# A graph layer on one core: edge statistics, scatters, picks, quotients and weight scaling put elsewhere in the order of work

### What is the reference?

```python
h = jnp.maximum(_layernorm(x), 0.0)
msg = relu(h[src]) + 1e-7
alpha = segment_softmax(msg * t, dst, N)
agg = segment_sum(msg * alpha, dst, N)
out = agg + h
z = relu(((out @ W1 + b1) - bn_mean) * rsqrt(bn_var + 1e-5) * bn_gamma + bn_beta)
z = z @ W2 + b2
return x + (h + z)
```

### What was edited?

Seven things move. VectorE's statistics of the edge rows go from slots 11 and 12 to slots 3 and 5, and GpSimd's norm of them from between the two output halves to ahead of both. The scatters of sorted edges are split: 12 ahead of group 2's outputs, 8 after its last two output scatters. The 20 picks go five by five into groups 3 to 6. The quotient steps of the tail begin in the first product's first step, and SyncE loads their operands in halves, with the bias rows of each half of a group between. The destinations come into three buffers that are loaded during the weight work, and are copied one for a slot. ScalarE in place of VectorE scales W2. The last `x_low` slot of the tail is 12 and not 11.

```diff
-    TAIL_SLOT = (0, 1, 4, 7, 9, 11)
-
-    QUOTIENT_STEP = ((), (), (), (), (), (), (0,), (1,), (2, 3), (4, 5), (6, 7), (8, 9))
-    QUOTIENT_SLOT = ((10,), (11,), (), (12,), (13,), (14, 15), (16, 17), (18,), (19,), (20, 21), (22, 23), (), (), ())
+    TAIL_SLOT = (0, 1, 4, 7, 9, 12)
+
+
+    QUOTIENT_STEP = ((), (0, 1), (2,), (3, 4), (5,), (6,), (7,), (8, 9), (10,), (11,), (), ())
+    QUOTIENT_SLOT = ((), (), (), (12, 13), (), (14, 15), (16, 17), (), (18, 19), (), (20, 21), (22, 23), (), ())
+    FIRST_STEP = ((), (), (), (), (), (), (0,), (1,), (2, 3), (4, 5), (6, 7), (8, 9))
+    FIRST_SLOT = ((10,), (11,)) + QUOTIENT_SLOT[2:]
     SCAN_SLOT = (1, 2, 3, 4, 5, 6, 8, 9, 10, 11, 12, 13)
     STAT_STEP = (1, 2, 4, 5)
-    EDGE_SLOT = 11
+    EDGE_SLOT = (3, 5)
+    FIRST_EDGES = 12
+    PICKS = 5
...
+            def dst_in(r):
+
+                wait(sp, row_taken, r - 2)
+                sp.dma_start(dst_row[r % 3], dst[GW * r:GW * (r + 1)].partition_broadcast(R)).then_inc(in_dstrow[r % 3], 16)
+
             sp.wait_ge(abs_used, KC)
             bias_rows(-1)
             sp.wait_ge(perm_ready, 1)
@@ -288,11 +299,11 @@
                 for s in range(2):
                     sp.dma_start(ebuf[:, 2 * D * (i % 2) + D * s:2 * D * (i % 2) + D * (s + 1)],
                                  W2[P * (i + MH * s):P * (i + MH * s + 1), :]).then_inc(in_w2part[i % 2], 16)
-
-            sp.wait_ge(w2_ready, MH)
-            for i in range(5):
-                wait(sp, row_taken, i)
-                sp.dma_start(dst_row, dst[GW * i:GW * (i + 1)].partition_broadcast(R)).then_inc(in_dstrow, 16)
+                if i == 1:
+                    for r in range(3):
+                        dst_in(r)
+            for r in range(3, 5):
+                dst_in(r)
...
+            agg_get(TAIL, 0)
+            agg_get(TAIL, 1)
+            bias_rows(TAIL - 1, (0, 1))
             with sp.Fori(TAIL + 1, NG) as q:
-                agg_get(q)
-                bias_rows(q - 1)
+                agg_get(q, 0)
+                bias_rows(q - 2, (2, 3))
+                agg_get(q, 1)
+                bias_rows(q - 1, (0, 1))
+            bias_rows(NG - 2, (2, 3))
...
             def rows_move(g, more, beside=None):
                 for u in range(2):
-                    if beside is not None and u == 1:
-                        beside()
                     for t in (2 * u, 2 * u + 1):
                         wait_turn(pool, fin_step, SLOTS * g + TILE_DONE[t] + 1, pool_turn)
                         pool.indirect_dma_start(out, bass.IndirectOffsetOnAxis(ap=idx_s[:, t:t + 1], axis=0), base[:, t, :],
                                                 None, bounds_check=bound, oob_is_err=False).then_inc(rows_out[t], 16)
+                    if beside is not None and u == 1:
+                        beside()
                     if more >= 1:
...
             def put_edges(lo, hi):
-                pool.wait_ge(pos_ready, 1)
+                pool.wait_ge(pos_ready, 1 if hi <= FIRST_EDGES else 2)
                 for j in range(lo, hi):
                     pool.indirect_dma_start(sorted_dram, bass.IndirectOffsetOnAxis(ap=pos_i[0:R, j:j + 1], axis=0), pair_i[0:R, j, :],
                                             None, bounds_check=bound_e, oob_is_err=False).then_inc(edges_put, 16)
 
-            rows_move(2, 2, lambda: put_edges(0, 12))
-            put_edges(12, ET)
+            put_edges(0, FIRST_EDGES)
+            rows_move(2, 2, lambda: put_edges(FIRST_EDGES, ET))
...
-            def beside_edges():
-                edge_norm(0)
-                pick_rest(0, 10)
-
-            rows_move(3, 2, beside_edges)
-            pick_rest(10, ET)
-
-            with pool.Fori(EDGE0 + 1, EDGE_END) as g:
+            edge_norm(0)
+            rows_move(EDGE0, 2, lambda: pick_rest(0, PICKS))
+            for g in range(EDGE0 + 1, EDGE0 + ET // PICKS):
                 rows_next(g + 1)
                 indices(g)
                 edge_pair(g - EDGE0, g)
-                rows_move(g, 2, lambda: edge_norm(g - EDGE0))
+                edge_norm(g - EDGE0)
+                rows_move(g, 2, lambda: pick_rest(PICKS * (g - EDGE0), PICKS * (g - EDGE0 + 1)))
+            with pool.Fori(EDGE0 + ET // PICKS, EDGE_END) as g:
+                rows_next(g + 1)
+                indices(g)
+                edge_pair(g - EDGE0, g)
+                edge_norm(g - EDGE0)
+                rows_move(g, 2)
...
             def w2_blocks_high(i):
+                if i == 0:
+                    act.wait_ge(w2s_ready, 1)
+                act.wait_ge(in_w2part[i % 2], 32 * (i // 2 + 1))
+                for s in range(2):
+                    ins = act.activation(part(i)[:, D * s:D * (s + 1)], part(i)[:, D * s:D * (s + 1)], ACT.Copy,
+                                         scale=v_w2[:, i + MH * s:i + MH * s + 1])
+                ins.then_inc(w2b_scaled, 1)
                 act.wait_ge(w2b_scaled, i + 1)
+                if i == 0:
+                    act.wait_ge(w1l_ready, W1C)
...
-            def w2_blocks(i):
-                dve.wait_ge(in_w2part[i % 2], 32 * (i // 2 + 1))
-                for s in range(2):
-                    ins = dve.tensor_scalar(part(i)[:, D * s:D * (s + 1)], part(i)[:, D * s:D * (s + 1)],
-                                            v_w2[:, i + MH * s:i + MH * s + 1], None, ALU.mult)
-                ins.then_inc(w2b_scaled, 1)
-
             def w2_blocks_low(i):
...
-            def count_setup():
-                dve.memset(count3[:, :, :], 0.0)
-                for i in range(5):
-                    dve.wait_ge(in_dstrow, 16 * (i + 1))
-                    dve.tensor_copy(dst_cols[:, :, 25 * i:25 * (i + 1)], dst_row.rearrange("p (q j) -> p j q", j=ET)).then_inc(row_taken, 1)
-                dve.wait_ge(row_taken, 5)
+            def count_row(r):
+                dve.wait_ge(in_dstrow[r % 3], 16 * (r // 3 + 1))
+                dve.tensor_copy(dst_cols[:, :, 25 * r:25 * (r + 1)], dst_row[r % 3].rearrange("p (q j) -> p j q", j=ET)).then_inc(row_taken, 1)
+                if r == 4:
+                    dve.memset(count3[:, :, :], 0.0)
+                    dve.wait_ge(row_taken, 5)
...
+                    if sort == 2 and i == 1:
+                        place_edges(0, FIRST_EDGES)
...
-                    if edges is not None and slot in (EDGE_SLOT, EDGE_SLOT + 1):
-                        statistics(edges, slot - EDGE_SLOT, hrow, bnraw_e, mv_e, e_rows_in, e_bn_raw, e_mv_ready, 2)
+                        place_edges(FIRST_EDGES, ET)
+                        rest_nodes()
+                    if edges is not None and slot in EDGE_SLOT:
+                        statistics(edges, EDGE_SLOT.index(slot), hrow, bnraw_e, mv_e, e_rows_in, e_bn_raw, e_mv_ready, 2)
```

More of the change, by code:

```diff
@@ L167, in gnn_layer @@
         dst_cols = ebuf[0:R, 1250:2500].bitcast(i16).rearrange("p (j q) -> p j q", j=ET)
-        dst_row = ebuf[0:R, 2500:3000].bitcast(i32)
+        dst_row = [hrow_flat[0:R, GW * i:GW * (i + 1)].bitcast(i32) for i in range(3)]
         tied = ebuf[0:R, 2500:2500 + R]
@@ L188, in gnn_layer @@
         pq, pc = pb("pq"), pb("pc")
-        in_edges, in_dstrow, in_vecs, in_t = map(sem, ("in_edges", "in_dstrow", "in_vecs", "in_t"))
+        in_edges, in_vecs, in_t = map(sem, ("in_edges", "in_vecs", "in_t"))
+        in_dstrow = [sem(f"in_dstrow_{i}") for i in range(3)]
         in_w1 = [sem(f"in_w1_{c}") for c in range(KC)]
@@ L209, in gnn_layer @@
         w2max_ready, w2max_all = sem("w2max_ready"), sem("w2max_all")
-        w2b_scaled, w2b_high, w2b_low = sem("w2b_scaled"), sem("w2b_high"), sem("w2b_low")
+        w2s_ready, w2b_scaled, w2b_high, w2b_low = map(sem, ("w2s_ready", "w2b_scaled", "w2b_high", "w2b_low"))
         w2t_ready, w2t_high, w2_ready = sem("w2t_ready"), sem("w2t_high"), sem("w2_ready")
@@ L344, in _, with agg_get @@
             sp.wait_ge(scan_step, SCAN_STEPS * THIRDS * NE)
[L346 to L358, removed]
-            with sp.Fori(TAIL + 1, NG) as q:
-                agg_get(q)
-                bias_rows(q - 1)
+            def agg_get(q, p):
+                wait(sp, quot_step, 3 * (KC * (q - TAIL) + KH * p))
+                sp.dma_start(cutp[:, 0:PW], far_dram[bass.ds(GW * (q - TAIL) + PW * p, PW)].partition_broadcast(P)).then_inc(cut_in, 16)
+                for k in range(KH):
+                    two, at = slice(2 * k, 2 * k + 2), bass.ds(GW * (q - TAIL) + PW * p, PW)
+                    wait(sp, xl_ready, KC * q + KH * p + k - 2)
+                    sp.dma_start(msg[:, two, :], agg_dram[two, :, at].rearrange("c p e -> p c e")).then_inc(agg_back[k], 16)
+                    sp.dma_start(sums[:, two, :], sums_dram[two, :, at].rearrange("c p e -> p c e")).then_inc(agg_back[k], 16)
+            agg_get(TAIL, 0)
+            agg_get(TAIL, 1)
+            bias_rows(TAIL - 1, (0, 1))
+            with sp.Fori(TAIL + 1, NG) as q:
+                agg_get(q, 0)
[3 more added lines that the diff above has]
+            bias_rows(NG - 2, (2, 3))
```

(50 more changed lines are left out.)

### Where does the old version spend its time?

One profiled execution on the slowest core, in us unless ns is written; L12 is line 12 of the kernel. 1 busy time (PEld: TensorE's weight loads), 2 busy tenths in 40 slices (PEclk: granted clock), 3 DMA queues, 4 the chain that ended last, 5 costly groups with the idle time before them and its releaser, 6 DMA issues.

```text
span 2185.1 us, 28953 instructions
## 1 busy us (share of the span) xinstructions
PE 1897.0 (87%) x10101; PEld 1031.4 (47%) x10101; DVE 1320.8 (60%) x2442; ACT 658.8 (30%) x932; POOL 664.9 (30%) x889
## 2 busy tenths in 40 slices
PE   6646999949878989989898989898989998989897
PEld 5313454525344545445454545454544444545444
DVE  5784697414374756657474747475675757575842
ACT  3341314112234241514242333424231323222230
POOL 1452313262623233333323242323222221314120
PEclk9977999979989999999999999999999999999999
DMA  6511524435415344343526162534445352616140
GB/s 225 122 47 41 137 46 99 73 73 74 89 63 127 81 108 101 87 123 87 124 66 146 61 146 62 127 83 106 104 99 135 91 147 67 159 46 174 45 100 29
DMA packets 109095, 214.14 MB, mean 98 GB/s; under 512 B 29070, under 2 KB 63035, under 8 KB 109035
## 3 DMA queue, kind: packets, MB, share of 16 engines
q0 software_dynamic: 38720, 133.06, 26.6%
q1 hardware_dynamic: 70315, 80.30, 13.3%
HBM read 135.67 MB, written 46.88 MB: 84 GB/s over the span
## 4 chain that ended last, share of the span: by engine, by line
PE 58%; DMA 13%; DVE 11%; issue 8%; POOL 7%; ACT 2%; SPq 0%; POOLq 0%; DVEq 0%; ACTq 0%
PE pa L704 5%; PE pa L705 5%; PE pa L706 5%; PE ps L679 5%; PE ps L681 5%; PE ps L680 5%; DMA base<-L_gnn_b_dram 3%; DMA base<-x_dram,idx_x 3%; PE pq L679 3%; PE pq L680 3%; PE pq L681 3%; DMA base<-xin 3%; PE pc L679 3%; PE pc L681 2%; PE pc L680 2%
## 5 line engine op out<-in xcount | busy, mean ns | idle before, releaser
L704 PE MATMUL pa<-w2c,ops_all 128*128 128x384 f16 x960 | 324.9, 338 | 63.5 <-DVE base L1082 53.6
L1057 DVE TENSOR_TENSOR ops_all<-hid,ops_all 128x500 f16<-128x500 f32 x120 | 83.4, 695 | 418.4 <-ACT ops_all L797 418.4
L705 PE MATMUL pa<-w2c,ops_all 128*128 128x384 f16 x960 | 323.8, 337 | 0.0
L706 PE MATMUL pa<-w2c,ops_all 128*128 128x384 f16 x960 | 323.4, 337 | 0.0
L679 PE MATMUL ps<-xth,w1h 128*128 128x500 f16 x720 | 270.9, 376 | 0.0
L681 PE MATMUL ps<-xth,w1l 128*128 128x500 f16 x720 | 269.7, 375 | 0.0
L680 PE MATMUL ps<-xtl,w1h 128*128 128x500 f16 x720 | 269.5, 374 | 0.0
L457 POOL DMA_INDIRECT out_dram<-base,idx_s x80 | 83.2, 1039 | 463.3 <-DVE base L1082 446.9
L1069 DVE TENSOR_TENSOR ops_all<-hid,ops_all 128x1000 f16<-128x1000 f32 x120 | 145.6, 1213 | 115.7 <-ACT ops_all L802 111.1
L419 POOL DMA_INDIRECT base<-x_dram,idx_x x76 | 128.8, 1695 | 257.9 <-DMA base<-L_gnn_b_dram 239.1
L802 ACT ACTIVATE ops_all<-hid 128x1000 f16<-128x1000 f32 x120 | 124.3, 1036 | 227.5 <-DVE hid L1065 227.5
(11 more groups left out here) (242 smaller groups left out, 3733.5 us busy)
## 6 DMA issues: line engine op xcount, KB each, us to landing
base<-L_gnn_b_dram SPq DMA_DIRECT2D x80, 384.0 KB, 4.1
base<-xin POOLq DMA_DIRECT2D x80, 384.0 KB, 4.0
sums_scratch<-ebuf SPq DMA_DIRECT2D x30, 250.0 KB
agg_scratch<-ebuf SPq DMA_DIRECT2D x30, 250.0 KB, 2.9
ebuf<-agg_scratch SPq DMA_DIRECT2D x30, 250.0 KB, 4.4
ebuf<-sums_scratch SPq DMA_DIRECT2D x30, 250.0 KB, 5.1
w2c<-L_gnn_W_dram SPq DMA_DIRECT2D x6, 768.0 KB, 8.0
ops_all<-L_gnn_W_dram SPq DMA_DIRECT2D x3, 1536.0 KB, 19.3
```

The source lines that it names most:

```text
L704: pe.matmul(o[:, 0:HALF], rows_h, w2c[:, 0, weights, m, :], start=(begins and m == 0), stop=False, skip_group_check=True)
L705: pe.matmul(o[:, 0:HALF], rows_h, w2c[:, 1, weights, m, :], start=False, stop=False, skip_group_check=True)
L706: mm = pe.matmul(o[:, 0:HALF], rows_l, w2c[:, 0, weights, m, :], start=False, stop=(m == MH - 1), skip_group_check=True)
L1057: dve.tensor_tensor(ops[:, 1, 0:2, i, 0:PW], h[:, :, 0, :], ops[:, 0, 0:2, i, 0:PW], ALU.subtract)
```

### How fast was the old version?

| what | before |
|---|---|
| median of 3 runs | 2192.71 us (2191.36 to 2194.45) |
| the profiled execution | 2186.86 us, span 2185.1 us |
| TensorE (PE) busy | 1897.0 us, 87% |
| VectorE (DVE) busy | 1320.8 us, 60% |
| ScalarE (ACT) busy | 658.8 us, 30% |
| GpSimd (POOL) busy | 664.9 us, 30% |
| mean granted TensorE clock | 0.942 of full speed |

### Faster or slower?

Faster: a run takes 8.2% less time than it did.

The changed kernel takes 2015.14 us (median of 3 runs, 2011.0 to 2015.59) against 2192.71 us: ratio 0.9184, 95% interval 0.9163 to 0.9205, so 177.6 us less. The two profiled executions have spans of 2185.1 and 2013.5 us, 171.6 us apart.

What follows compares the result with a forecast made beforehand. TensorE, busy 87% of the span, was taken to bound the kernel. Savings of 65 (edge loop), 40 (sorting and picks), 15 (head) and 25 (tail) summed to 145 us, so 2048, say 2050 us, range 2000 to 2105.

Steps and rivals of the forecast that it cites:

- four waits of TensorE: Whole kernel: four waits carry nearly all of TensorE's idle time, and each stands where the change acts.
- Edge loop: Edge loop: TensorE's 76.3 us wait for the edge norm goes, about 95 us gross with low clock, net 65 us.
- The part given back: Edge loop: VectorE stands still for the edge rows' gather before finishes that free TensorE's banks, 3 us in each of nine groups.
- Sorting and picks: Edge sort's 30.6 us wait and the 20.6 us issue wait: with scatters and picks spread out, about 40 us go.
- Head: Head: early destinations remove most of a 12.8 us finish wait; moving W2's scaling relieves VectorE, loads ScalarE; 15 us for both.
- Tail: Tail: waits of about 36 us for finishes and 15 us for low x; quotient steps spread, about half go, 25 us.
- The way to slower: Both loops: VectorE becomes the limit, delaying operands some 12 us in each of fifteen groups, near 2210 us; chance of slower 0.04.

### Why was the prediction right, and which terms were too small?

The forecast was 2050 us, from 2000 to 2105 us; 2015 us was measured. The saving was forecast at 143 us and is 177.6 us. The main cause of the measured outcome: TensorE, 87% busy before, waits less. The profiled spans differ by 171.6 us. The largest part, 61.5 us, comes from nine groups of the edge loop, where VectorE's statistics of the edge rows come earlier and GpSimd's small norm of them no longer stands behind two tiles of output work. With the norm put back there alone, and everything else changed, the kernel took 2099.5 us. GpSimd's timeline of one such group before, then the same norm in the changed kernel:

```profile
1074.44 1.04 POOL L401 DMA_INDIRECT xin<-x_dram,idx_g  x1 [2.25 <-issue]
1075.55 0.24 POOL L408 TENSOR_SCALAR ln_e<-mv_e 128x1 f32<-128x1 f32 x1
```

```profile
1039.68 0.24 POOL L422 TENSOR_SCALAR ln_e<-mv_e 128x1 f32<-128x1 f32 x1 [3.00 <-DVE mv_e L1020]
```

Before, the norm ran 12.2 us after the start of the group that needs it (1063.3); now it runs 29.5 us ahead of that start (1069.2).

The forecast named four waits of TensorE as nearly all of its idle time. They were 210.6 of 288.1 us, and only two of them went: the waits for the edge norm (76.3 us) and the one marked issue (20.6 us). The wait for ScalarE's rows fell from 60.1 to 36.8 us, the one for finishes from 53.6 to 47.8 us.

- **Edge loop, forecast 65 us, measured 61.5 us.** The forecast: the wait for the edge norm goes, about 95 us with the low clock behind it, and 3 us come back in each of nine groups. By these figures it is 68 us net, not 65. The chain was read rightly. What the forecast took as one step, statistics earlier and norm ahead of the outputs, the runs show to be two halves that work only together. With the statistics put back into the late slots alone the kernel took 2087.5 us: the norm then holds the outputs behind it, and TensorE waits for the next group's rows. Either half alone left the nine groups longer than before the change: 924.3 us with the norm put back, 918.7 us with the statistics put back, 912.6 us before.
- **The part given back, forecast 3 us a group in nine groups.** Measured 2.2 to 4.6 us of waiting for a finish in eight of them; the ninth, group 13, has no edge statistics, no wait, and takes 90.4 us in place of 92.8 to 98.1 us. The reason given, VectorE standing still for the gather of edge rows in front of the finishes, is in the trace (2.03 us in group 9), and with the statistics in the late slots these waits fall to 0.9 us or less. The forecast put no low clock behind them, and it stands there in most of these groups (0.72 over 6 us in group 9). With group 13 as the measure, an estimate, the nine groups save some 99 us gross and give some 37 us back, not 27: that the net came so near is in part luck.
- **Sorting and picks, forecast 40 us, measured 41.8 us** (groups 3 and 4). The forecast: these two waits stand behind twenty scatters and twenty picks in GpSimd's queue. The waits of 30.6 and 20.6 us became 10.2 us and none. The trace bears the chain out; no run put the scatters or the picks back alone. In group 3 before, the last of eight scatters stood right in front of the norm of the x rows; now only the gather that ends at 442.26 does:

```profile
485.33 1.19 POOL L533 DMA_INDIRECT sorted_scratch<-pair_i,pos_i  x1 [0.30 <-issue]
486.59 0.24 POOL L408 TENSOR_SCALAR ln<-mv 128x1 f32<-128x1 f32 x1
```

```profile
442.34 0.24 POOL L422 TENSOR_SCALAR ln<-mv 128x1 f32<-128x1 f32 x1
```

- **Head, forecast 15 us, measured 25.3 us in group 0.** The term was too small: it was held down because scaling W2 loads ScalarE, whose rows TensorE awaits. The longest wait for those rows fell instead, from 27.1 to 24.1 us, and one of 4.0 us in the first product went. In the kernel before, ScalarE stood idle for the scaled W2, as these lines of its timeline show:

```profile
120.38 0.84 ACT L810 ACTIVATE w2c<-ebuf 128x768 f16<-128x768 f32 x1 [6.32 <-DVE ebuf L1103]
...
132.85 0.84 ACT L810 ACTIVATE w2c<-ebuf 128x768 f16<-128x768 f32 x1 [6.65 <-DVE ebuf L1103]
```

  So it had the time: with the scaling back on VectorE group 0 takes 138.2 us and not 127.6; with the destinations loaded late it takes 141.6 us. At the end of the kernel these show less: 2016.7 and 2022.7 us against 2015.1. So the 25.3 us are what group 0 gained, not what the two moves are worth to the whole kernel.
- **Tail, forecast 25 us, measured 45.6 us.** This term was the most mis-sized. The forecast: TensorE's waits behind the crowded quotient steps, some 51 us, go by about half. That half was a guess: in groups 15 to 18 they fell from 39.6 to 7.7 us, by 31.9 us. The other 13.7 us are left to matmuls at a better clock, which the forecast counted in the edge loop and left out here: the second product of one tail group ran at a mean granted clock of 0.91 before and 1.00 after. With the old quotient steps and last `x_low` slot alone these four groups took 422.5 us and the kernel 2068.4 us; with the old order of loads alone the kernel took 2032.8 us.
- **The way to slower.** The forecast's rival: VectorE becomes the limit, 12 us in each of fifteen groups, near 2210 us (by these figures, on 2048 us, nearer 2228). VectorE did not become the limit: it is busy 65% of the span, and no wait for it in groups 15 to 18 exceeds 2.5 us. Group 14, which keeps the old first-product steps (the last stages of the scans still run there), takes 107.0 us after 106.0 us: where the crowding stayed, nothing was gained.

Over the whole kernel TensorE issues the same 10,101 matmuls in 1866.1 us of busy time and not 1897.0 us: 30.9 us of the 171.6 us are clock, the rest holes. The page "TensorE: Matmul & The Clock Gate" of the Trainium skill, in its section "HAM oscillation — how this bites in real kernels", describes a loop in which the wait of each turn puts the matmuls behind it back on the lower clock, every time. The trace agrees in part: behind a wait of 3.21 us the matmuls of the edge loop start 0.32 us apart in place of 0.16, but behind waits of 2.17 and 2.22 us in groups 8 and 11 the granted clock stays at 1.00.

### What carries over to other kernels?

In an in-order queue a short instruction costs what stands in front of it: find the engine that the limiting one waits for, and look at what that engine did before, not at the instruction named. When such an instruction is moved forward, its input must be there by then, or it holds up everything that was put behind it; here either move alone left the nine groups of the edge loop no shorter (924.3 and 918.7 us after 912.6 us), and both together took 61.5 us off. Side work on a busy engine belongs where that engine has time in the same stretch, and a hole closed can also give back the lower clock behind it (30.9 us in this kernel).

### What did the runs show of the hardware?

VectorE's operations of two inputs are slow while GpSimd does elementwise work on tiles of 128x384. In the head of the changed kernel, GpSimd's and VectorE's timelines:

```profile
129.32 2.47 POOL L486 TENSOR_TENSOR ebuf<-ebuf 128x384 f32<-128x384 f32 x1 [1.51 <-DVE w2c L1131]
131.88 1.83 POOL L488 TENSOR_TENSOR ebuf<-ebuf 128x384 f32<-128x384 f32 x1
...
135.17 1.05 POOL L492 TENSOR_TENSOR ebuf<-ebuf 128x384 f32<-128x384 f32 x1
```

```profile
126.53 0.41 DVE L1088 TENSOR_TENSOR hid<-hid 128x250 f32<-128x250 f32 x1
...
130.86 1.99 DVE L1096 TENSOR_TENSOR ops_all<-hid,ops_all 128x1000 f16<-128x1000 f32 x1
...
135.29 1.21 DVE L1087 TENSOR_TENSOR hid<-hid 128x250 f32<-128x250 f32 x1
```

An operation of two inputs of 250 elements takes 1.21 us in place of 0.41, one of 1000 elements 1.99 us where the mean over the kernel is 1.21 us (1207 ns). The former ends at 136.50, just behind GpSimd's operation, which ends at 136.22. Statistics of one input take their usual 0.55 us beside the same GpSimd work (at 122.59, inside an operation of GpSimd from 121.69 to 123.53). The page "GPSIMD Engine Reference" of the Trainium skill, section "Key points", says that GpSimd shares its interfaces to SBUF with VectorE and that VectorE's instructions of two SBUF inputs contend with it; the trace agrees, and adds the size.
